# Reordering the score products of each attention group: four full-height ones, then four half-height ones

### What does this kernel compute?

```python
q = (x @ Wq.T + bq)...; k = (x @ Wk.T + bk)...; v = (x @ Wv.T + bv)...
scores = jnp.einsum('bhnd,bhjcd->bhnjc', q, kc) / jnp.sqrt(Dh)
scores = jnp.clip(scores, -10.0, 10.0)
scores = jnp.where(mask == 0, -10.0, scores)
attn = jax.nn.softmax(scores, axis=-1)          # over the 256 keys of a chunk
ctx = jnp.einsum('bhnjc,bhjcd->bhnd', attn, vc)
out = layernorm(ctx @ Wo.T + bo + x) * gamma + beta
```

### What was edited?

The function takes a group instead of a step. It waits once for the clips of both steps of the group before, then makes the four full-height products of both steps, then the four half-height ones. The signal for the first step is given after its half-height products, that is after six products instead of four; the signal for the second stays with the eighth product. At the start, the waits for queries and keys stand together ahead of the first product.

```diff
--- before.py
+++ after.py
@@ -1006,26 +1006,29 @@
                                                 lambda part, c: w_rr[part][:, FH + c, :], t)
                         ins.then_inc(vproj_done, 1)
 
-            def scores(s):
-                t, (kb, pair) = s // STEPS, place(s)
-                if s >= 2:
-                    pe.wait_ge(clip_done, s - 1)
-                if s == 0:
+            def scores(g):
+                steps = (2 * g, 2 * g + 1)
+                if g:
+                    pe.wait_ge(clip_done, 2 * g)
+                else:
                     pe.wait_ge(q_done, T * PAIRS)
-                if s == 1:
                     pe.wait_ge(k_done, T * PAIRS)
-                if s < STEPS and kb % TB == 0 and pair == 0:
-                    pe.wait_ge(k_in[kb // TB], 32)
-                if s % STEPS == 0:
-                    pe.wait_ge(q_in[t], 32)
-                    pe.wait_ge(qlo_done, t + 1)
-                for i in range(2):
-                    pe.matmul(psS[:, s % 2, i, :], k_rr[:, pair, i, kb * P:(kb + 1) * P],
-                              q_rr[:, t % 2, pair, i], start=True, stop=False)
-                for i, rows in enumerate(half_rows):
-                    ins = pe.matmul(psS[:, s % 2, i, :], k_rr[rows, pair, i, kb * P:(kb + 1) * P],
-                                    q_lo[rows, t % 2, pair], start=False, stop=True)
-                ins.then_inc(scores_done, 1)
+                for s in steps:
+                    t, (kb, pair) = s // STEPS, place(s)
+                    if s < STEPS and kb % TB == 0 and pair == 0:
+                        pe.wait_ge(k_in[kb // TB], 32)
+                    if s % STEPS == 0:
+                        pe.wait_ge(q_in[t], 32)
+                        pe.wait_ge(qlo_done, t + 1)
+                    for i in range(2):
+                        pe.matmul(psS[:, s % 2, i, :], k_rr[:, pair, i, kb * P:(kb + 1) * P],
+                                  q_rr[:, t % 2, pair, i], start=True, stop=False)
+                for s in steps:
+                    t, (kb, pair) = s // STEPS, place(s)
+                    for i, rows in enumerate(half_rows):
+                        ins = pe.matmul(psS[:, s % 2, i, :], k_rr[rows, pair, i, kb * P:(kb + 1) * P],
+                                        q_lo[rows, t % 2, pair], start=False, stop=True)
+                    ins.then_inc(scores_done, 1)
 
             def numerators(g):
                 if g == 0:
@@ -1141,8 +1144,7 @@
             pe.wait_ge(const_in, 16 * NCONST)
             for k in range(ENDG):
                 if k < GROUPS:
-                    scores(2 * k)
-                    scores(2 * k + 1)
+                    scores(k)
                 for half, c in picked(k):
                     broadcast(half, c)
                 if 1 <= k <= GROUPS:
```

### What did one profiled run look like?

How to read it: one execution, slowest core, us unless ns; L and a number is a source line. 1 busy time by engine, 2 the same in 40 slices (tenths; PEclk the granted TensorE clock), 3 DMA queues, 4 the chain that set the end, 5 groups by cost and what they waited for, 6 DMA issues and landing times. The chain is left out here.

```text
span 686.2 us, 10802 instructions; the slowest of 8 cores (678.7 to 686.2 us)
## 1 busy us (share of the span) xinstructions
PE 589.2 (86%) x4301; PEld 353.4 (51%) x4301; DVE 540.7 (79%) x724; ACT 387.0 (56%) x458; POOL 425.1 (62%) x300
## 2 busy tenths in 40 slices
PE   1986989999799889799789899775489989999995
PEld 0875323333234223234223243344389989999995
DVE  4954655868868999797999888977799788978744
ACT  3672456647544437344355463411599697979930
POOL 6213686776785468764568764360438799897861
PEclk9997799999889979899889999877589999999998
DMA  7959753330100000200010000001201011110002
GB/s 195 267 171 225 174 137 94 120 92 1 32 1 0 2 1 0 62 0 1 1 31 1 1 2 1 0 0 33 63 1 32 1 33 32 32 32 2 2 32 93
DMA packets 29010, 34.28 MB, mean 50 GB/s; under 512 B 2528, under 2 KB 18720, under 8 KB 28960
## 3 DMA queue, kind: packets, MB, share of 16 engines
q1 hardware_dynamic: 28960, 33.59, 18.4%
HBM read 27.27 MB, written 2.13 MB: 43 GB/s over the span
## 5 line engine op out<-in xcount | busy, mean ns | idle before, releaser
L671 ACT ACTIVATE e_sb<-e_sb 128x1024 f32<-128x1024 f32 x128 | 135.2, 1058 | 177.9 <-DVE e_sb L777 174.1
L777 DVE SCALAR_TENSOR_TENSOR e_sb<-psS,mask 128x1024 f32<-128x1024 f32 x128 | 150.8, 1215 | 48.7 <-PE psS L1026 46.3
L1465 PE MATMUL psA<-xy,ring_p 128*128 128x195 bf16 x1024 | 177.0, 250 | 12.9 <-DVE ring_p L1392 7.7
L1465 PE MATMUL psA<-xy,ring_s 128*128 128x195 bf16 x1024 | 176.9, 250 | 0.0
L1040 PE MATMUL psND<-e_sb,v_sb 128*32 128x512 f32 x1024 | 138.1, 662 | 2.0 <-ACT num L600 1.7
L511 POOL TENSOR_TENSOR e_sums<-e_sb 128x1024 f32<-128x1024 f32 x42 | 106.1, 2526 | 46.3 <-ACT e_sb L671 31.0
L1023 PE MATMUL psS<-q_rr,k_rr 128*128 128x512 f32 x256 | 100.1, 474 | 34.3 <-DVE e_sb L777 27.4
L1346 ACT ACTIVATE ring_s<-eiB,xr 128x1024 int8<-128x1024 f32 x112 | 118.0, 1135 | 0.0
L1465 PEld LDWEIGHTS psA<-xy,ring_p 128*128 128x128 fp8e4 x1024 | 100.8, 98 | 14.6 <-issue 8.4
L1465 PEld LDWEIGHTS psA<-xy,ring_s 128*128 128x128 fp8e4 x1024 | 100.5, 98 | 0.3
L1023 PEld LDWEIGHTS psS<-q_rr,k_rr 128*128 128x128 f32 x256 | 40.4, 196 | 101.5 <-DVE e_sb L777 61.4
(11 more groups left out here) (157 smaller groups left out, 807.8 us busy)
## 6 DMA issues: line engine op xcount, KB each, us to landing
xr<-adjT SPq DMA_DIRECT2D x24, 512.0 KB, 4.9
eiB<-ei_between SPq DMA_DIRECT2D x7, 512.0 KB, 5.2
wh<-x SPq DMA_DIRECT2D x4, 512.0 KB, 9.5
e_sb<-adjT SPq DMA_DIRECT2D x1, 2048.0 KB, 15.9
x<-adjT SPq DMA_DIRECT2D x1, 2048.0 KB, 20.6
k_rr<-e_sb SPq DMA_DIRECT2D x8, 256.0 KB, 7.2
q_rr<-q_rr SPq DMA_DIRECT2D x8, 256.0 KB, 5.3
xr<-x SPq DMA_DIRECT2D x4, 512.0 KB, 5.3
```

What stands on the lines that cost most here:

```text
L671: act.activation(e_sb[:, s % ES], e_sb[:, s % ES], ACT.Exp, scale=SCALE).then_inc(exp_done, 1)
L777: dve.scalar_tensor_tensor(out=e_sb[:, s % ES], in0=psS[:, s % 2], scalar=-CLIP_RAW, in1=mask[:, kb, cols][:, None, :].to_broadcast([P, 2, ...
L1465: ins = pe.matmul(psA[:, i % BANKS, br * PARTS * XW:(br + 1) * PARTS * XW], part[:, n % RING, k, tt * TW + j * P:tt * TW + (j + 1) * P], x ...
```

### How long did it take before?

| | us |
|---|---|
| time before, median of 3 runs | 688.93 (688.45 to 690.89) |
| span of the profiled execution, slowest core | 686.2 |
| PE busy | 589.2 (86%) |
| VectorE busy | 540.7 (79%) |
| ScalarE busy | 387.0 (56%) |
| GpSimd busy | 425.1 (62%) |
| score products, full height (L1023), x256 | 100.1, 474 ns each |
| score products, half height (L1026), x256 | 69.1, 536 ns each |
| clip (L777), x128 | 150.8, 1215 ns each |
| idle time of PE before L1023 | 34.3, of it 27.4 until a clip ended |
| idle time of VectorE before L777 | 48.7, of it 46.3 until scores ended |

### What did the forecast say?

The prediction took TensorE and VectorE as nearly level in layer 0's 64 groups, with savings counting only where TensorE sets the pace. It summed 689 - 10 (switches) + 12 (waits) to about 691 us, range 680 to 699.

### What happened to the run time?

New time over old: 1.0083, so slower.

The changed kernel takes 694.13 us (median of 6 runs, 692.99 to 695.78) beside 688.69 us before (median of 6 runs). The ratio is 1.0083, 95% interval 1.006 to 1.0105: slower by 5.4 us. In some executions the cores of one die show a lower clock and take longer; the ratios, intervals and mean clocks here leave these out, the medians do not.

The account below looks back on a forecast made before the run.

Parts of the forecast that it names:

- its likelier side: Whole kernel: slower by over 0.5%, chance 0.38, against 0.30 for within 0.5% and 0.32 for faster by over 0.5%.
- the saving of 10 us: Layer 0 score products: one switch fewer per group, worth about 5 us in the first third and another 5 us later.
- the cost of 12 us: Layer 0 loop: waiting for both clips costs some 0.9 us at each of about 14 places, 12 to 13 us.
- 0.24 us for one switch: Score products: two full-height take 0.67 us, two half-height 0.43; the extra 0.24 is put down to the switch between heights.
- some 42 of the 64 groups: Layer 0 groups where TensorE sets the pace: about 22 in the first third and perhaps 20 later, 5 us each part.
- the later signal: First step of each group: scores ready after four full and two half products instead of two and two, about 0.43 us later.
- 14 places: Layer 0 groups where TensorE waits for both clips: 9 old real waits and 5 new, some 0.9 us each.
- 1.17 us of lost overlap: Wherever VectorE is behind: a pair of clips takes 2.34 us, so waiting for both loses 1.17 us of overlap.
- way to a faster kernel, 681 us: Layer 0: VectorE's lumps and queued work cover later start and new waits; switches save 12 us net of 4 at waits.
- Its rival that nothing is saved: Score products: the 0.24 us belongs to each full-height product instead, nothing is saved, 701 us; no separate chance given.

### Why was the prediction right or wrong?

The prediction was 691 us, most likely slower or the same, with 680 to 699 as its range; measured were 694.13 us. The direction came out as its likelier side said, and the two mechanisms that it named, fewer changes of height and one wait for both clips, are the ones that act. But the saving of 10 us and the cost of 12 us were both set too high, and the start had no term. That the sum still came within 3 us is luck in part, as the errors largely cancel.

**The main cause.** In the changed kernel TensorE waits for the clips of both steps of the group before, not for one (a clip is VectorE's work on a step's scores, and frees their banks). With that wait alone, in the old order of the products, the kernel took 698.84 us beside 689.18 us: 9.7 us. In the changed order it cost about 4 us: with the wait divided into two again, and the start of the loop as before, the order ran at 688.92 us, even with the 689.83 us of the kernel before alongside (ratio 0.9983); with one wait at 692.27 us beside 689.18 (1.0053). The order itself gave nothing that could be measured once the waits were two, so the wait is what makes the change a loss, and the new start, where the waits for all queries and keys stand ahead of the first product, adds 1.3 us (691.08 us beside 689.83 us with that alone, which could still be nothing by its interval). Together -0.9 for the order, +4.0 for the wait and +1.3 for the start make +4.4 of the 5.4 us; the remaining 1.0 us is within the uncertainty of the runs. The parts depend on each other: taken the other way round, the wait is +9.7 us and the order then gives 6.6 of it back, much nearer to the prediction's 12 and 10.

**What the switches cost: mis-sized.** The prediction took 0.24 us for one switch, as the excess of two full-height products (0.67 us) over two half-height ones (0.43). Measured, four full-height products take 1.13 us and four half-height ones 0.66, so 0.40 us a group is saved, some 25 us of TensorE. The 0.43 us of two half-height products (64 rows, in two sets of rows) held an excess of 0.20 us too: without it they take 0.23 us, as much as one full-height product. The excess is paid once in every unbroken run of products of one height, and the change goes from four such runs in a group to two. The Trainium skill, "TensorEngine Tiling (Array Packing)", section "Key Properties", says that a change of the tiling mode drains TensorE and that tiles work independently. The trace agrees with both, the products over 128 rows, over 64 rows and with 32 columns being three such modes: 0.20 us at each change, and half-height products on two sets of rows in the time of one.

**Where the saving counts: too much.** The prediction gave the saved time of TensorE full worth in some 42 of the 64 groups, 10 us. Against the old order with one wait the changed order gained 6.6 us (698.84 to 692.27), with two waits 0.9 us, though a group saves 0.40 us of TensorE and not the assumed 0.24. What cuts it is, by the rows, the later signal: VectorE is told of the first step's scores after six products instead of four. The prediction named it but gave it no price of its own. Timeline of PE and DVE after:

```profile
323.17 1.28 PE L1024 MATMUL psS<-q_rr,k_rr 128*128 128x512 f32 x4
...
325.02 2.35 DVE L777 SCALAR_TENSOR_TENSOR e_sb<-psS,mask 128x1024 f32<-128x1024 f32 x2 [0.71 <-PE psS L1029]
```

and before, at the corresponding group:

```profile
319.44 0.82 PE L1023 MATMUL psS<-q_rr,k_rr 128*128 128x512 f32 x2
...
320.82 2.35 DVE L777 SCALAR_TENSOR_TENSOR e_sb<-psS,mask 128x1024 f32<-128x1024 f32 x2 [0.25 <-PE psS L1026]
```

The clips start 1.85 us after the first score product instead of 1.38, and VectorE is idle for 0.71 us instead of 0.25. With the second step turned round, which saves only half as much of TensorE but keeps the early signal and the two waits, the kernel took 685.64 us, 3.5 us under before. That this difference comes from the signal is argued from the rows and not shown: no run delayed the signal alone in the old order, and the mean granted clock, 0.924 in the runs of the turned kernel and 0.919 in those of the changed order with two waits, is another difference between the two.

**The waits: right mechanism, wrong count and price.** The prediction had 14 places where the one wait makes TensorE stand still, 9 old and 5 new, at 0.9 us, 12 to 13 us in all. At the old places its 1.17 us of lost overlap is about right: with the one wait alone most of them lasted 1.1 us longer, and there were 11 to 13 of them for 10 or 11. In the changed kernel there are 33, and 22 of them are new, most of them shorter than 0.6 us, down to 0.23. These new ones come from the wait and the later signal together: the changed order with two waits had 17 to 21. Early in the loop both clips of a group are through 4.12 us after its first product, where it was 3.65 before, and the next group, which came after 4.04 us before, now comes after 4.17. The prediction counted the 0.43 us of the later signal, but, five places apart, not that with the one wait it would make TensorE wait in groups that had slack. TensorE's idle time until a clip ended rose from 27.4 to 52.0 us, which is nearly all of the 26.6 us by which its busy time fell. But idle time is not all lost time: against two waits in the same order TensorE waited some 17 us longer (52.0 to 53.5 us on the 8 cores, for 34.4 to 37.4), and the part that reached the end was about 4 us. At one long lump of VectorE's other work, about 305 us, the loss was larger than the 1.17 us of lost overlap: 1.8 us as a mean of 8 cores. TensorE was idle there for 3.42 us instead of 1.70 on the slowest core, and then made the whole group at 1.2 GHz (granted clock 0.50) in 3.15 us instead of 1.79; before, the first step still had the full clock. The Trainium skill, "TensorE: Matmul & The Clock Gate", section "HAM oscillation — how this bites in real kernels", describes how waits put TensorE back to the lower clock again and again. The trace agrees in part: after the same idle time of 3.42 to 3.45 us two of the 8 cores made the next four full-height products at the lower clock, in 2.00 us, and six at the full one, in 1.13. What the clock costs in all was not separated. Over all cores and runs its mean is 0.9205 in the changed kernel and 0.9215 in the kernel before, run beside the experiments, which suggests a small part of the 5.4 us; with the one wait alone in the old order it is 0.9157, and there it may be a larger part of the 9.7 us.

**The start: overlooked.** The change also puts the wait for the last keys ahead of the first product. Before, the first step's scores were made while VectorE still corrected the keys; after, the first clip starts 3.27 us after the corrections instead of 1.24. Not all of the 2.0 us may reach the end: alone it cost 1.3 us with an interval from 0 to 2 us.

**The other side.** The prediction's way to a faster kernel, 681 us, needed VectorE's queued work to cover the new waits. It covered them only in part, and the switches saved were worth little at the end. Its rival that nothing is saved, because each full-height product costs more in itself, fell with the first timeline: four of them take 1.13 us and not 1.34.

### What carries over to other kernels?

When two engines pass work back and forth and both are busy most of the time (here 91% and 82% of the loop before), look at how early each hands over, and not only at how much one of them has to do: here a reordering that saved 0.40 us of TensorE a group brought nothing that could be told even with its two waits, and one that saved 0.20 us but kept every wait and the first signal as early as before brought 3.5 us. For a pair of buffers, add up the time from the first product of a group to the end of its last clip: once that is more than the time from group to group, and one wait stands for both, a saving in the products is lost in waits. One wait for two buffers looks tidy and costs the overlap of the first with the second; put each wait right ahead of the first product that needs it. To price a switch, compare a run of two products with a run of four of the same kind, not two kinds with each other, as both can hold the same excess.

### What did the runs show of the hardware?

Each unbroken run of score products over 128 or over 64 rows costs about 0.20 us beyond its products at the full clock, also where it follows the 32-column products with v: two full-height products took 0.66 us and four 1.13, two half-height ones 0.43 and four 0.66, all from start to start. At 1.2 GHz four full-height products took 2.00 us and four half-height ones 1.15, as the windows after show. And two half-height products on different rows, into different banks, take together the 0.23 us of one full-height product (0.66 less 0.43, and half of 1.13 less 0.66). The granted clock after the same idle time is not the same on every core: after 3.42 to 3.45 us, two of 8 cores ran the next four full-height products in 2.00 us and six in 1.13.
